# The last group of four images of an attention and routed expert kernel taken as two halves of two images

### What is the reference?

```python
h = concat([tokens_of(x), txt], axis=1)                  # 32 x 114 x 256
xn = layernorm(h)
q, k, v = xn @ Wq, xn @ Wk, xn @ Wv                      # 16 heads of 64
attn = softmax(causal(q @ k.T / 8))                      # by image and head
h = h + xn + (attn @ v) @ Wo
x2 = layernorm(h)
gates = softmax(x2 @ router_w + router_b)                # 8 experts
mask = one_hot(top_k(gates, 2)).sum(1)
pos = cumsum(mask, axis=0) - 1                           # place in the expert's list
mask = mask * (pos < capacity)                           # capacity 570
buf[e, pos] = x2                                         # dispatch
out = gelu(buf @ w1 + b1) @ w2 + b2                      # by expert
h = h + x2 + sum_e(gates * mask * out[e, pos])
```

### What does the change do?

The last group (LAST = 7) becomes two units, images 0 and 1 and images 2 and 3. The steps of the last group take all eight pairs of heads of images 0 and 1 first, then those of images 2 and 3. Its Q and K chunks are made for two images at a time, 16 of each and 228 tokens wide, where they were 8 of each and 456 wide; one K and one Q in each step, from three steps before the group begins. O, Y, L, routing, C and the scatters of the first half stand in the last steps of the group and in the five steps behind it; those of the second half stand at the end, where those of the whole group stood. The routing of the group before is done earlier too: its parts 0 to 4 at steps 12 to 14 and its count at step 15 of the last group. In `route`, `im` is the slice of the unit's images, so that each operation covers two images for the halves.

```diff
-ROUTE_PARTS = (2, 5, 5, 6, 5, 5)
-ROUTE_STEPS = sum(ROUTE_PARTS)
+LAST = G - 1
+UNITS = G + 1
+ROUTE_PARTS = [(2, 5, 5, 6, 5, 5)] * LAST + [(2, 4, 5, 6, 3, 4), (2, 4, 5, 6, 2, 4)]
...
+        slot_last = place("slot_last", [T, TOPK, GB], I32)
...
+        ROUTE_LAST = {12: (0,), 13: (1, 2), 14: (3, 4)}
         AT_C = 2
         AT_DISPATCH = 4
-        def chunk_at(g, n):
-            name, c = ("Q", (n + 2) // 2) if n % 2 == 0 else ("K", (n + 3) // 2)
-            return (name, HP * g + c) if HP * g + c < HP * G else None
+        FIRST_HALF, SECOND_HALF = LAST, LAST + 1
+        AT_HALF_O, AT_HALF_Y, AT_HALF_L, AT_HALF_C = 13, 0, 1, 4
+        def unit_group(v):
+            return min(v, LAST)
+        def unit_images(v):
+            return range(GB) if v < LAST else range(2 * (v - LAST), 2 * (v - LAST) + 2)
+        def unit_slice(v):
+            return slice(unit_images(v)[0], unit_images(v)[-1] + 1)
+        def images_ready(v):
+            return GB * unit_group(v) + unit_images(v)[-1] + 1
+        def routed_after(v, part):
+            return sum(sum(p) for p in ROUTE_PARTS[:v]) + sum(ROUTE_PARTS[v][:part + 1])
+        def dispatched_by(v):
+            return sum(TOPK * len(unit_images(w)) for w in range(v + 1))
+        def pair_at(m):
+            f, n = divmod(m, PAIRS)
+            return (f, n // 2, 2 * (n % 2)) if f < LAST else (f, n % HP, 2 * (n // HP))
+        def qk_jobs(N):
+            g, n = divmod(N, PAIRS)
+            name, c = ("Q", HP * g + (n + 2) // 2) if n % 2 == 0 else ("K", HP * g + (n + 3) // 2)
+            u = N + 3 - PAIRS * LAST
+            if N >= 0 and c < HP * LAST:
+                return [(name, c)]
+            return [("K", HP * LAST + u), ("Q", HP * LAST + u)] if u in range(PAIRS) else []
+        def qk_at(c):
+            u = c - HP * LAST
+            if u < 0:
+                return slice(0, GT), c % HP, c % 2, slice(0, GT)
+            return slice(u // HP * 2 * T, (u // HP + 1) * 2 * T), u % HP, u // 2 % 2, slice(u % 2 * 2 * T, (u % 2 + 1) * 2 * T)
...
+                jobs += [(name, c, {"K": "a", "Q": "d"}[name]) for name, c in qk_jobs(PAIRS * g + n)]
...
+            if g == LAST and n == AT_HALF_O:
+                jobs += [("O", 2 * LAST + b, "d") for b in unit_images(FIRST_HALF)]
+            if g == LAST and n == PAIRS - 1:
+                jobs.append(("C", LAST - 1, "d"))
+            if g == G and n == AT_HALF_Y:
+                jobs += [("Y", KC * FIRST_HALF, "a"), ("Y", KC * FIRST_HALF + 1, "d")]
+            if g == G and n == AT_HALF_L:
+                jobs.append(("L", FIRST_HALF, "d"))
+            if g == G and n == AT_HALF_C:
+                jobs.append(("C", FIRST_HALF, "d"))
...
-        JOBS += [("O", 2 * G - 2, "d"), ("O", 2 * G - 1, "d"), ("Y", KC * (G - 1), "a"), ("Y", KC * (G - 1) + 1, "d"), ("L", G - 1, "d"), ("C", G - 1, "d")]
+        JOBS += [("O", 2 * LAST + b, "d") for b in unit_images(SECOND_HALF)]
+        JOBS += [("Y", KC * SECOND_HALF, "a"), ("Y", KC * SECOND_HALF + 1, "d"), ("L", SECOND_HALF, "d"), ("C", SECOND_HALF, "d")]
...
+            def dispatch(v, i):
+                after((routed, routed_after(v, 5)), (slots_cleared, 16 * (E + 1)))
                 b, j = divmod(i, TOPK)
-                pool.indirect_dma_start(slots, bass.IndirectOffsetOnAxis(ap=slot[:, j, b:b + 1], axis=0),
-                                        rows[k % 2][:, b, :], None, bounds_check=E * CAP - 1, oob_is_err=False).then_inc(dispatched, 16)
+                b += unit_images(v)[0]
+                slots_of = slot if v < LAST else slot_last
...
+                if g == LAST and n == PAIRS - 1:
+                    rstd(FIRST_HALF, vareps2, rstd2_done, ve2, rstd2, unit_slice(FIRST_HALF))
             for i in range(TOPK * GB):
-                dispatch(G - 2, i)
-            rstd(G - 1, vareps2, rstd2_done, ve2, rstd2)
-            for i in range(TOPK * GB):
-                dispatch(G - 1, i)
+                dispatch(LAST - 1, i)
+            for i in range(TOPK * 2):
+                dispatch(FIRST_HALF, i)
+            rstd(SECOND_HALF, vareps2, rstd2_done, ve2, rstd2, unit_slice(SECOND_HALF))
+            for i in range(TOPK * 2):
+                dispatch(SECOND_HALF, i)
...
+                if g == G and n == AT_HALF_Y + 1:
+                    drain_y(FIRST_HALF)
+                if g == G and n == AT_HALF_L + 1:
+                    router_exp(FIRST_HALF)
                 if g + 2 < G and n == AT_PACK:
                     pack(g + 2)
-            drain_y(G - 1)
-            router_exp(G - 1)
+            drain_y(SECOND_HALF)
+            router_exp(SECOND_HALF)
...
+            def drain_last_o(b):
+                dve.wait_ge(filled, job_filled("O", 2 * LAST + b))
+                dve.wait_ge(out_set, 48 * LAST)
+                dve.tensor_tensor(h2[:, b, :], job_bank("O", 2 * LAST + b)[0:T, 0:D], hx[LAST % 2][:, b, :], ALU.add).then_inc(dve_drained, 1)
...
+                    if k < LAST:
+                        latest()
+                        step(dve.tensor_scalar(tokid[:, :], tokid[:, :], float(GT), None, ALU.add))
...
+                    for b in images:
+                        if v < LAST or b + 1 < GB:
+                            latest()
+                            step(dve.tensor_tensor(before[:, b + 1, :], before[:, b, :], chosen[:, b, :], ALU.add))
...
+            def half_statistics(v):
+                for b in unit_images(v):
+                    drain_last_o(b)
+                    dve.wait_ge(dve_drained, drained_by("O", 2 * LAST + b, "d"))
+                    statistics(b, h2, st2, stats2)
+                moments(images_ready(v), unit_images(v), st2, mv2, stats2, moments2)
+                vareps(v, mv2, ve2, moments2, vareps2, unit_slice(v))
...
+                if g == G and n == 0:
+                    route(LAST - 1, 5)
+                if g == G and n == AT_HALF_Y + 1:
+                    drain_y(FIRST_HALF)
+                if g == G and n == AT_HALF_L + 1:
+                    route(FIRST_HALF, 0)
...
+                    if n != AT_L + 1:
+                        for part in (ROUTE_NOW if g < LAST else ROUTE_LAST).get(n, ()):
+                            route(g - 1, part)
+                if 1 < g < G and n in ROUTE_NEXT and n != AT_C + 1:
                     route(g - 2, ROUTE_NEXT[n])
+                if g == LAST and n == AT_HALF_O + 1:
+                    half_statistics(FIRST_HALF)
+                if g == LAST and n == PAIRS - 1:
+                    for b in unit_images(FIRST_HALF):
+                        normalise_rows(FIRST_HALF, b)
+                if g == G and n == AT_HALF_L + 1:
+                    route(FIRST_HALF, 1)
+                    route(FIRST_HALF, 2)
+                if g == G and n == AT_HALF_L + 2:
+                    route(FIRST_HALF, 3)
+                    route(FIRST_HALF, 4)
...
+            route(FIRST_HALF, 5)
+            half_statistics(SECOND_HALF)
+            for b in unit_images(SECOND_HALF):
+                normalise_rows(SECOND_HALF, b)
+            drain_y(SECOND_HALF)
             for part in range(6):
-                route(G - 1, part)
+                route(SECOND_HALF, part)
...
+            def project_last_o(b):
+                dst = claim("O", 2 * LAST + b)
+                pe.wait_ge(o_lo, PAIRS * LAST + HP * (b // 2 + 1))
+                for c in range(HP):
+                    m = halves(dst[0:T, 0:D], (oT_hi[:, c, b * T:(b + 1) * T], oT_lo[:, c, b * T:(b + 1) * T]),
+                               (wo_hi[:, c, :], wo_lo[:, c, :]), c == 0, c == HP - 1, pe)
+                m.then_inc(filled, 1)
...
+                    for d in (HP * f + c,) if f < LAST else (HP * f + N % PAIRS, HP * f + N % PAIRS + 1):
...
+                if g == LAST and n == AT_HALF_O:
+                    for b in unit_images(FIRST_HALF):
+                        project_last_o(b)
+                if g == LAST and n == PAIRS - 1:
+                    count_places(LAST - 1)
+                if g == G and n == AT_HALF_Y:
+                    transpose_tokens("Y", FIRST_HALF, rows[LAST % 2], xn2_done)
+                if g == G and n == AT_HALF_L:
+                    logits(FIRST_HALF)
+                if g == G and n == AT_HALF_C:
+                    count_places(FIRST_HALF)
+            for b in unit_images(SECOND_HALF):
+                project_last_o(b)
+            transpose_tokens("Y", SECOND_HALF, rows[LAST % 2], xn2_done)
+            logits(SECOND_HALF)
+            count_places(SECOND_HALF)
```

More of the change, by code:

```diff
@@ L282, in step_jobs @@
                     jobs.append(("O", 2 * (g - 1) + n - AT_O, "d"))
-            if n == AT_C and g > 1:
-                jobs.append(("C", g - 2, "d"))
+                if n == AT_C and g > 1:
+                    jobs.append(("C", g - 2, "d"))
+            if g == LAST and n == AT_HALF_O:
[8 more added lines that the diff above has]
+                jobs.append(("C", FIRST_HALF, "d"))
             return jobs
@@ L631, in _, with router_exp @@
```

(101 more changed lines are left out.)

148 lines of the change are left out of this document (66 added, 82 removed).

### What did one profiled run look like?

How to read it: one execution, slowest core, us unless ns; L and a number is a source line. 1 busy time by engine, 2 the same in 40 slices (tenths; PEclk the granted TensorE clock), 3 DMA queues, 4 the chain that set the end, 5 groups by cost and what they waited for, 6 DMA issues and landing times.

```text
span 902.6 us, 19862 instructions
## 1 busy us (share of the span) xinstructions
PE 837.1 (93%) x6897; PEld 755.2 (84%) x6897; DVE 559.4 (62%) x2433; ACT 508.1 (56%) x1686; POOL 374.4 (41%) x677
## 2 busy tenths in 40 slices
PE   4799999999999999999999999998249999999996
PEld 4688898888888889888888878978239999999996
DVE  3567438557665774855856677473337876668771
ACT  3477646656664674665666477372045655556551
POOL 2144324355543643725544465375212324431334
PEclk9799999999999999999999999997559999999999
DMA  8334120021012003102100100100345545544322
GB/s 242 89 96 132 64 66 12 1 65 41 18 35 64 24 1 87 33 2 63 40 10 19 36 18 2 31 11 5 115 117 161 139 97 145 124 113 115 69 28 27
DMA packets 61908, 57.64 MB, mean 64 GB/s; under 512 B 26783, under 2 KB 56651, under 8 KB 61696
## 3 DMA queue, kind: packets, MB, share of 16 engines
q1 hardware_dynamic: 41170, 45.15, 16.5%
q0 software_dynamic: 18944, 9.76, 6.7%
q10 hardware_dynamic: 1696, 1.49, 0.6%
HBM read 34.25 MB, written 21.89 MB: 62 GB/s over the span
## 4 chain that ended last, share of the span: by engine, by line
PE 79%; DVE 11%; issue 4%; ACT 2%; POOL 2%; DMA 2%; POOLq 0%; DVEq 0%
PE bank L359 14%; PE bank L360 13%; PE bank L361 13%; PE score_bank L1168 5%; PE o_bank L1189 5%; PE pT_bank L1177 5%; PE bank L1083 4%; DVE sm L928 2%; PE o_bank L359 2%; PE o_bank L360 2%; PE o_bank L361 2%; PE score_bank L359 2%; PE score_bank L360 2%; PE score_bank L361 2%; PE bank L1144 2%
## 5 line engine op out<-in xcount | busy, mean ns | idle before, releaser
L544 POOL TENSOR_SCALAR pr<-pr,rc 114x114 f32<-114x114 f32 x512 | 180.9, 370 | 294.5 <-DVE rc L962 293.5
L674 ACT ACTIVATE pr<-sm,nb 114x114 f32<-114x114 f32 x512 | 192.3, 383 | 7.7 <-DVE nb L932 7.6
L570 POOL DMA_INDIRECT out_dram<-yout,dest x40 | 74.0, 1850 | 163.4 <-ACT yout L718 161.9
L928 DVE CUSTOM_DVE_ANT_0 sm<-score_bank,mask 114x114 f32<-114x114 f32 x512 | 109.9, 272 | 50.9 <-PE score_bank L1168 50.9
L359 PE MATMUL bank<-xT_hi,wqkv_hi 128*128 128x456 f32 x256 | 105.1, 411 | 2.5 <-DVE qT L748 1.3
L668 ACT ACTIVATE pT<-pT_bank 114x456 f32<-114x456 f32 x128 | 70.6, 551 | 54.7 <-PE pT_bank L1177 54.7
L674 ACT ACTIVATION_READ_ACCUMULATOR pr<-sm,nb 114x1 f32 x512 | 99.2, 194 | 0.0
L360 PE MATMUL bank<-xT_lo,wqkv_hi 128*128 128x456 f32 x256 | 94.4, 369 | 0.0
L361 PE MATMUL bank<-xT_hi,wqkv_lo 128*128 128x456 f32 x256 | 94.3, 368 | 0.0
L526 POOL DMA_INDIRECT slots_dram<-rows,slot x64 | 75.8, 1185 | 35.3 <-DVE slot L907 19.0
L650 ACT ACTIVATE oT_hi<-o_bank 128x228 fp32r<-128x228 f32 x128 | 45.4, 355 | 77.5 <-PE o_bank L1189 67.6
(11 more groups left out here) (198 smaller groups left out, 2214.4 us busy)
## 6 DMA issues: line engine op xcount, KB each, us to landing
stage_a<-in_L_ffn_w_dram SPq DMA_DIRECT2D x8, 1024.0 KB, 4.9
stage_b<-in_L_ffn_w_dram SPq DMA_DIRECT2D x8, 1024.0 KB, 7.1
slots_dram<-fill SPq DMA_DIRECT2D x8, 605.6 KB
xs<-slots_dram SPq DMA_DIRECT2D x8, 605.6 KB
pix<-in_x_dram SPq DMA_DIRECT2D x96, 36.0 KB, 2.2
hraw<-in_txt_dram SPq DMA_DIRECT2D x8, 308.0 KB
out_dram<-h SPq DMA_DIRECT2D x8, 308.0 KB
pix<-pix SPq DMA_DIRECT2D x7, 216.0 KB, 2.5
```

What stands on the lines that cost most here:

```text
L544: p = pool.tensor_scalar(pr[:, m % 4, i, :], pr[:, m % 4, i, :], rc[:, m % 4, i:i + 1], 1.0, ALU.mult, ALU.mult)
L570: pool.indirect_dma_start(out, bass.IndirectOffsetOnAxis(ap=dest[e % 2][:, t:t + 1], axis=0), yout[:, t, :], None, compute_op=ALU.add).the ...
L674: a = act.activation(pr[:, N % 4, i, :], sm[:, N % 2, i, :], ACT.Exp, bias=nb[:, N % 2, i:i + 1], scale=SCALE, accum_out=rs[:, N % 4, i:i ...
L928: m = dve.tensor_tensor_reduce(sm[:, N % 2, i, :], score_bank[i % 2][0:T, o:o + T], mask[:, :], 1.0, NEG, ALU.add, ALU.max, mx[:, N % 2, i ...
```

### How long did it take before?

| | |
|---|---|
| time before, median of 3 runs | 906.12 us (904.69 to 908.83) |
| time of the profiled execution | 904.56 us |
| span of its profile | 902.6 us |
| mean granted TensorE clock | 0.966 |
| PE busy | 837.1 us (93%) |
| PEld busy | 755.2 us (84%) |
| DVE busy | 559.4 us (62%) |
| ACT busy | 508.1 us (56%) |
| POOL busy | 374.4 us (41%) |

### What was expected?

The serial chain behind the last steps (O, layer norm, routing, scatters) was taken to hold up the experts; rstd +3.3, routing -3.7 and scatters -5.8 sum to -6.2 us, with a possible earlier scatter start, giving 899.5 us, range 892.5 to 904.5.

### Did it help?

The kernel now needs 0.54% more time.

The change made the kernel slower: 911.93 us (910.05 to 913.52, 15 runs) against 906.34 us (904.44 to 908.85, 15 runs), a ratio of 1.0054 with a 95% interval of 1.0044 to 1.0064. Forecast was 899.5 us, within 892.5 to 904.5.

A forecast was written before the change was run, and what follows sets the result against it.

The forecast's parts named there:

- the end is serial and the experts wait for it one to one: Behind the last steps: O, layer norm, routing and scatters run serially; ending this chain earlier gains time one to one.
- rstd to the first scatter falls by 3.7 us: Serial end: half the normalising, transposes and logits, and fewer count adds, take 11.5 us in place of 15.2.
- the four scatters save 5.8: Last scatters on GpSimd: four take 5.4 us in place of 11.2 us.
- twelve scatters on GpSimd bound the second rstd: GpSimd must issue twelve scatters ahead of the second rstd, at 1.43 us each, lasting to 636 or 637 us.
- the attention ending near 623.5 us: Last group's steps: attention ends near 623.5 us, the second O near 630, its variance ready near 632.
- the scatters beginning near 619: GpSimd's queue of twelve scatters starts from about 619 us, with some chance of an earlier start.
- this rstd comes 3.3 us late: Second half's rstd, behind the twelve scatters on GpSimd: some 3.3 us later than before the change.
- 2 of 6 us were to disappear into gaps: First half's 48 O matmuls, some 6 us ahead of the last scores: 2 us falls into TensorE gaps.
- The narrow chunks and the first half's Y and L: Last group's steps: narrow chunks with the first half's Y and L cost 2 us more.
- The way in which it might end slower: Last steps: early routing on DVE ahead of reductions stretches attention 8 us, with half-clock TensorE; ends at 909 us; slower 0.08.
- the falling clock: Last steps: TensorE falls to half clock in the waits, helping eat all the gain; part of the 909 us case.
- the 6.2 that the prediction had added up: Whole end of the kernel: +3.3 - 3.7 - 5.8 = -6.2 us, the experts behind it unchanged.

### Why was the prediction wrong?

**The main cause.** The kernel became 5.6 us slower because the attention's last steps, a chain through four in-order engines with little slack, were made to carry the first half's work, and everything that the experts wait for starts behind them. In the profile, the second rstd came at 649.9 us in place of 633.2, 16.7 us later, and the shorter end behind it gave back only 9.9. In the kernel after, that rstd stood behind twelve scatters on GpSimd, and these began right behind the last normalising of probabilities. That one came 16.6 us late (628.06 in place of 611.51), and the 16.6 us are: 4.8 by the first half of O ahead of the last scores; 5.2 by the narrow K and Q chunks, as in the kernel with only these, 1.6 of it at half clock; 1.5 that were already there when the group's first chunk began, within what profiled executions differ by; and 5.1 from the last scores to the last probabilities (12.3 us against 7.2). Behind the last probabilities TensorE lost another 5.0 us on the way to the second O (10.72 against 5.75), but rstd did not wait for this: its variance was there at 648.4. From the last probabilities to rstd it took 21.8 us, with the scatters between them, and 21.7 before, with O and the variance between them.

Runs bear out the parts. With only the first half of O one step later, behind the last scores and not ahead of them, the kernel took 905.5 us, 6.4 less. With the narrow chunks and the new order of heads alone, and the whole end as before, it took 910.7 us, 3.9 over the 906.7 us beside it. With the first half's transposes, logits, routing and count taken behind the last step, and the second rstd put ahead of its scatters on GpSimd, it took 906.3 us, the whole loss returned; which of these two did how much, no run shows. The returns do not add up to the loss, and need not: each change shortens a chain of which another part then takes over the end.

**What stretched the last steps.** VectorE's timeline of the kernel after, from the last scores on. It has to give a reciprocal (L1056) for each step before GpSimd can normalise the probabilities:

```profile
619.35 0.36 DVE L948 SCALAR_TENSOR_TENSOR g<-oh,rows 114x32 f32<-114x32 f32 x1
...
621.09 0.75 DVE L967 TENSOR_TENSOR before<-before,chosen 114x8 bf16<-114x8 bf16 x4
621.75 0.42 DVE L839 TENSOR_TENSOR h<-bank,hx 114x256 f32<-114x256 f32 x1
...
623.82 0.17 DVE L1056 RECIPROCAL rc<-rs 114x4 f32<-114x4 f32 x1
...
626.20 0.73 DVE L856 TENSOR_SCALAR rows<-h,mv,rstd 114x256 f32<-114x256 f32 x2 [1.93 <-POOL rstd L573]
...
627.79 0.17 DVE L1056 RECIPROCAL rc<-rs 114x4 f32<-114x4 f32 x1
```

ScalarE had ended the exponentials of these two steps at 620.37 and 622.54:

```profile
620.18 0.19 ACT L735 ACTIVATION_READ_ACCUMULATOR pr<-sm,nb 114x1 f32 x1
...
622.34 0.20 ACT L735 ACTIVATION_READ_ACCUMULATOR pr<-sm,nb 114x1 f32 x1
```

So the reciprocals came 3.5 and 5.3 us late, behind group 6's routing (from 619.35), the first half's statistics (from 621.75) and a wait for the first half's rstd. In the kernel before they came 0.3 and 0.1 us after the exponentials. With the first half's transposes, logits, routing and count behind the last step they came just as late, so it is group 6's routing and the first half's layer norm that stand ahead of them. With group 6's routing late as well, the last probabilities came 10.0 us after the last scores in place of 12.3; the share of the layer norm no run shows by itself. This fits what the Trainium skill says on the page "PSUM — Partial Sum Buffer", section "Engine vs sequencer instructions": the queues of ScalarE, VectorE and GpSimd are strict FIFO; the trace agrees, as a ready operation of 0.17 us waited 5.3.

**Point by point.** The prediction said that the end is serial and the experts wait for it one to one: right, 6.8 us at the last scatter against 7.1 in the span. It said that rstd to the first scatter falls by 3.7 us and the four scatters save 5.8: right, 15.2 became 11.1 (4.2 less) and 11.2 became 5.5 (5.7 less). It said that twelve scatters on GpSimd bound the second rstd, which was right as a mechanism, and that with the attention ending near 623.5 us and the scatters beginning near 619 this rstd comes 3.3 us late: this step failed. The attention ended at 635.5, the scatters began at 629.7, 10.7 us later than assumed, and lasted 20.2 us in place of some 17, as the fourth waited 3.6 us. So rstd came 16.7 us late.

The terms behind it were too small, or missing. Of the first half of O, 2 of 6 us were to disappear into gaps; 1.0 of 5.8 did, because O was issued ahead of the last scores, and the gaps that the profile of before showed (3.15 us busy of 5) lay behind them. The narrow chunks and the first half's Y and L were put at 2 us together; the chunks alone cost 3.9 in the time and 5.2 in the profile. And the sum had no term for operations on VectorE that stand ahead of the steps' own; that is the 5.1 us up to the last probabilities.

The way in which it might end slower was named in the prediction, with routing ahead of the last reductions, 8 us of stretch and 909 us, and a chance of 0.08. Its first half was part of what happened, beside O and the chunks, which it did not name; the falling clock, its second half, was not what made it slow: with TensorE kept busy by matmuls of which nothing is used and at full clock through the stretch, the kernel took 911.0 us, and the last probabilities were normalised 12.3 us after the last scores, as without. Those matmuls overran the waits that they filled, so that this run alone does not price the clock behind the last probabilities; with the first half of O behind the last scores the granted clock was 1.00 to 0.95 up to 628 us, and the same work up to the last weighted values took 3.8 us in place of 6.4. The Trainium skill's page "TensorE: Matmul & The Clock Gate", section "What's actually happening", says that the clock gate follows how busy the engine has been; the trace agrees (1.00 up to 622 us, with 0.11 us of work from 620 to 622, then 0.68 for two microseconds and 0.50 behind them), but here the half clock followed from the waits.

The queue of scatters held rstd back by only some 1.5 us in the kernel after (the variance was there at 648.4, rstd ran at 649.9), because the second O came late too. It showed once the attention was shorter: with the first O behind the last scores, putting rstd ahead of the first half's four scatters took the kernel from 905.5 to 902.2 us, 0.995 of the kernel before (0.9929 to 0.9971). That is 4.6 us under the kernel before, of the 6.2 that the prediction had added up, and it took two placements that the change did not have.

Open are the shares of work and order in the run that returned the whole loss, the share of the first half's layer norm in the 5.1 us, and what the half clock costs between the last weighted values and the second O, where those matmuls overran their gap.

### What carries over to other kernels?

When work is moved under the last steps of a software pipeline, ask for each in-order queue what then stands behind it, not whether the engine has idle time: reciprocals of 0.17 us waited 3.5 and 5.3 us behind routing and statistics for which VectorE had the time. Ask whether bulk work on the pipeline's first engine can stand behind the last issue of its first stage and not ahead of it; here that one step made 6.4 us. And on the engine that issues scatters, put the small operation on which the serial end waits ahead of those that nobody waits for.

### What was not expected of the hardware?

In the loop's wake GpSimd's scatters paused once, always after the third, and not in the later series: 2.44 us before the change (between the scatters at 620.63 and 624.19), 3.57 after it, 4.07 with the chunks alone. The profile gives no releaser that explains it, and no run here tested it.

```profile
620.63 1.12 POOL L526 DMA_INDIRECT slots_dram<-rows,slot  x1 [0.30 <-issue]
624.19 1.13 POOL L526 DMA_INDIRECT slots_dram<-rows,slot  x1 [2.44 <-issue]
```

With the narrow chunks, some profiled executions (the kernel after, chunks alone, both with O behind the scores) had a short fall of the clock at the start of the last group, around 538 us, behind the wait for the token transposes; others of the same code there did not (0.50 for one window of 2 us here, 1.00 with the first half's work behind the steps):

```profile
538.00:540.00 2.00, 2.00 (x11) 1.80 (x12) 0.08 (x1) 0.77 (x4) 0.65 (x2) 0.50 0.03 8
```
